# A graph-attention layer on eight cores: v from two weight columns, own contexts first, whole words from the second block on, the dots split

**Profile.** The page is one execution under the profiler, slowest core; times in us unless marked ns, Lnnn a source line. Parts: engine busy times, 40 slices in busy tenths (PEclk is TensorE's granted clock), DMA queues, the critical chain, the costliest instruction groups (busy, mean ns, idle before and its releaser), DMA issues.

```text
span 204.7 us, 4303 instructions; the slowest of 8 cores (202.6 to 204.7 us)
## 1 busy us (share of the span) xinstructions
PE 180.2 (88%) x1578; PEld 154.1 (75%) x1578; DVE 175.0 (85%) x464; ACT 124.6 (61%) x251; POOL 7.3 (4%) x22
## 2 busy tenths in 40 slices
PE   0667489999999999999999999998999899999920
PEld 0324378888888888888888888886888687888810
DVE  2089999989898989898989798987989697999870
ACT  2047487293948575766575675839493766567480
POOL 2000000000000000000000000000000000000470
PEclk9999999999999999999999999999999999999996
DMA  5999999999999999999999999999999999950033
GB/s 87 289 335 308 363 319 335 354 338 344 335 346 315 352 330 354 320 315 319 318 359 343 343 331 343 335 339 331 353 327 344 323 352 295 327 207 2 3 112 104
DMA packets 10393, 60.63 MB, mean 296 GB/s; under 512 B 1280, under 2 KB 1536, under 8 KB 4352
## 3 DMA queue, kind: packets, MB, share of 16 engines
q1 hardware_dynamic: 10368, 60.30, 88.6%
HBM read 59.25 MB, written 1.05 MB: 295 GB/s over the span
## 4 chain that ended last, share of the span: by engine, by line
DVE 37%; DMA 34%; PE 10%; ACT 7%; issue 7%; SPq 2%; POOLq 0%; POOL 0%; DVEq 0%
DMA adjacency_words<-in_adj 30%; DVE adjacency_words L691 14%; DVE dot_products L629 12%; ACT adjacency_words L487 5%; DMA context_ring<-in_ctx 4%; DVE x_pairs L683 4%; PE accumulators L364 4%; PE accumulators L365 3%; PE accumulators L368 3%; DVE adjacency_words L730 2%; SPq L238 1%; DVE row_statistics L813 1%; DVE right_clipped L649 1%; ACT x_pairs L514 1%; ACT rows_out L533 1%
## 5 line engine op out<-in xcount | busy, mean ns | idle before, releaser
L364 PE MATMUL accumulators<-x_pairs,adjacency_words 128*128 128x257 f16 x512 | 117.2, 273 | 6.0 <-DVE adjacency_words L730 2.4
L365 PE MATMUL accumulators<-x_pairs,adjacency_words 128*128 128x257 f16 x512 | 117.2, 273 | 0.0
L691 DVE SCALAR_TENSOR_TENSOR adjacency_words<-row_words,column_words,adjacency_words 128x1024 f32<-128x1024 f32 x56 | 70.5, 1279 | 8.4 <-ACT adjacency_words L487 8.4
L368 PE MATMUL accumulators<-x_pairs,adjacency_words 128*128 128x257 f16 x512 | 70.2, 273 | 0.0
L364 PEld LDWEIGHTS accumulators<-x_pairs,adjacency_words 128*128 128x128 f16 x512 | 50.1, 98 | 14.4 <-issue 4.6
L487 ACT ACTIVATE adjacency_words<-adjacency_words 128x1024 f32<-128x1024 f32 x56 | 55.9, 1045 | 3.4 <-DMA adjacency_words<-in_adj 3.3
L368 PEld LDWEIGHTS accumulators<-x_pairs,adjacency_words 128*128 128x128 f16 x512 | 50.1, 98 | 6.2
L365 PEld LDWEIGHTS accumulators<-x_pairs,adjacency_words 128*128 128x128 f16 x512 | 50.1, 98 | 6.1
L629 DVE SCALAR_TENSOR_TENSOR dot_products<-context_ring,v_right 128x512 f32<-128x512 f32 x64 | 40.5, 684 | 0.0
L524 ACT ACTIVATE squares<-x_ring 128x512 f32<-128x512 f32 x28 | 17.4, 622 | 20.4 <-DMA x_ring<-in_x 20.3
L683 DVE SCALAR_TENSOR_TENSOR x_pairs<-x_ring,x_factors_scaled,x_pairs 128x256 f16<-128x256 f32 x56 | 24.7, 481 | 0.0
(11 more groups left out here) (66 smaller groups left out, 86.8 us busy)
## 6 DMA issues: line engine op xcount, KB each, us to landing
adjacency_words<-in_adj SPq DMA_DIRECT2D x31, 1024.0 KB, 30.7
context_ring<-in_ctx SPq DMA_DIRECT2D x16, 1024.0 KB, 30.2
x_ring<-in_x SPq DMA_DIRECT2D x14, 512.0 KB, 29.5
own_x<-in_x SPq DMA_DIRECT2D x2, 512.0 KB, 13.9
adjacency_words<-in_adj SPq DMA_DIRECT2D x2, 512.0 KB, 29.2
out_rows<-rows_out SPq DMA_DIRECT2D x3, 256.0 KB, 3.2
w_common_rows<-in_w_common SPq DMA_DIRECT2D x1, 512.0 KB, 5.5
out_rows<-rows_out SPq DMA_DIRECT2D x2, 128.0 KB, 3.8
```

Source lines behind the costliest of these rows:

```text
L364: nc.tensor.matmul(ps[:, g, 0:D + 1], hi, X[:, 0, 0:D + 1], start=first, stop=False)
L365: nc.tensor.matmul(ps[:, g, 0:D + 1], lo, X[:, 0, 0:D + 1], start=False, stop=False)
L368: return nc.tensor.matmul(ps[:, g, 0:D + 1], hi, X[:, 1, 0:D + 1], start=False, stop=last)
L691: nc.vector.scalar_tensor_tensor(out=w, in0=arow[:, :], scalar=t[:, jb:jb + 1], in1=w, op0=ALU.max, op1=ALU.min).then_inc(s_word, 1)
```

**Old kernel.**

| | before |
|---|---|
| median time, three runs | 207.54 us |
| time of the profiled execution | 206.51 us |
| span of its slowest core (core 5; all cores 202.6 to 204.7) | 204.7 us |
| TensorE busy | 180.2 us (88%) |
| VectorE busy | 175.0 us (85%) |
| ScalarE busy | 124.6 us (61%) |
| read from HBM | 59.25 MB, 295 GB/s over the span |

**Reference program.**

```python
in_fts = context @ W_common.T                  # context 8192x512, W_common 256x512
left  = in_fts @ w_left  + b_left
right = in_fts @ w_right + b_right
logits = left[:, None] + right[None, :]
logits = jnp.where(logits >= 0, logits, 0.2 * logits)
logits = jnp.where(adj_tensor <= 0.0, -jnp.inf, logits)
coefs = jax.nn.softmax(logits, axis=-1)
out = _layernorm(x + relu(coefs @ x))          # x 8192x256, adj 8192x8192, all float32
```

**Change tried.** Four things change. v is formed by four products with a stationary of the two weight columns, giving a 2x512 result that is copied to SBUF and spread over the partitions by two further products with columns of the identity. The contexts of chunks 0 and 1 are fetched in halves ahead of the adjacency, the first piece is fetched block by block, and in every later chunk the next context is issued between the chunk's two pieces. The left dots of both chunks come before the first words; only block 0 is formed in halves, from block 1 on the words are whole. And the right dots of the next chunk stand in two pairs around the third word, where all four stood behind the fourth.

```diff
 # SyncE
-            load_context(0)
+            load_own_context(0, 0)
+            load_own_context(0, 1)
+            load_own_context(1, 0)
             load_x(0)
-            load_piece(0)
-            load_context(1)
+            load_own_context(1, 1)
+            sp.dma_start(ring[:, 0, 0, :], adj[0][:, 0, :]).then_inc(s_adj0, 16)
+            sp.dma_start(ring[:, 0, 1, :], adj[0][:, 1, :]).then_inc(s_adj[0], 16)
             load_piece(1)
             load_x(1)
             for c in range(1, NCH):
-                for a in range(c * PPC, (c + 1) * PPC):
-                    load_piece(a)
+                load_piece(PPC * c)
                 if c + 1 < NCH:
                     load_context(c + 1)
+                load_piece(PPC * c + 1)
+                if c + 1 < NCH:
                     load_x(c + 1)
 # TensorE
+            for h in range(HB):
+                m = nc.tensor.matmul(ps[0:2, 5, 0:CIN], wcol[:, :, h], W[:, h, :], start=(h == 0), stop=(h == HB - 1))
+            m.then_inc(s_v2, 1)
+            pe.wait_ge(s_id, 2)
+            pe.wait_ge(s_vrows, 1)
             for c in range(2):
-                pe.wait_ge(s_wrep, c + 1)
-                for h in range(HB):
-                    m = nc.tensor.matmul(ps[:, 6 + c, 0:CIN], wrep[:, c, h, :], W[:, h, :], start=(h == 0),
-                                         stop=(h == HB - 1))
-                m.then_inc(s_v, 1)
+                nc.tensor.matmul(ps[:, 6 + c, 0:CIN], ident[0:2, c:c + 1].broadcast_to([2, P]), vrows[:, :], start=True,
+                                 stop=True).then_inc(s_v, 1)
...
-            pe.wait_ge(s_arow, 2)
-            for pair in range(CB // 2):
-                for jb in (2 * pair, 2 * pair + 1):
-                    x_high_ready(jb)
-                    pe.wait_ge(s_half, jb + 1)
-                    high_half(jb, range(GB))
-                    if jb == CB - 2:
-                        repeat_rows(1)
-                for jb in (2 * pair, 2 * pair + 1):
-                    low_half(jb, range(GB))
+            x_high_ready(0)
+            pe.wait_ge(s_half, 1)
+            high_half(0, range(GB))
             pe.wait_ge(s_arow, 4)
-            for jb in range(CB):
-                pe.wait_ge(s_word, jb + 1)
-                block(jb, range(GB, G)).then_inc(s_mm, 1)
-            for jb in range(CB, JB - CB):
+            pe.wait_ge(s_word, 1)
+            high_half(0, range(GB, G))
+            low_half(0, range(G)).then_inc(s_mm, 1)
+            for jb in range(1, JB - CB):
 # VectorE, behind v
             dve.wait_ge(s_v, 1)
-            left_dots(0)
+            left_dots(0, 0)
+            dve.wait_ge(s_vr, 1)
+            right_dots(0, range(HALF))
+            left_dots(0, 1)
             left_terms(0)
-            dve.wait_ge(s_vr, 1)
-            right_dots(0, range(2))
+            right_dots(0, range(HALF, CB))
+            clip(0)
             row_words(0)
-            right_dots(0, range(2, CB))
-            clip(0)
-            row_words_high(0)
+            left_dots(1, 0)
+            left_dots(1, 1)
+            left_terms(1)
+            within(0)
             pack(0)
+            row_words(1)
...
             half_words(0, 0)
-            half_words(0, 1)
-            low(0, (0, 1))
-            left_dots(1)
-            half_words(0, 2)
-            left_terms(1)
-            half_words(0, 3)
-            low(0, (2, 3))
-            row_words(1)
-            right_dots(1, range(CB - 1))
+            row_words_high(1)
             dve.wait_ge(s_arow, 4)
             half_words(1, 0)
-            half_words(1, 1)
-            right_dots(1, range(CB - 1, CB))
+            low(0, (0,))
+            words(1)
+            low(0, (1, 2))
+            words(2)
+            low(0, (3,))
+            right_dots(1, range(HALF))
+            words(3)
+            right_dots(1, range(HALF, CB))
             clip(1)
-            half_words(1, 2)
-            half_words(1, 3)
+            within(1)
             for c in range(1, NCH - 1):
                 pack(c)
                 words(c * CB)
                 low(c, (0, 1))
                 words(c * CB + 1)
                 low(c, (2, 3))
+                right_dots(c + 1, range(HALF))
                 words(c * CB + 2)
+                right_dots(c + 1, range(HALF, CB))
+                clip(c + 1)
                 words(c * CB + 3)
-                if c + 1 < NCH:
-                    right_dots(c + 1)
-                    clip(c + 1)
+                within(c + 1)
```

More of the change, by code:

```diff
@@ L43, in build @@
     HB = HID // P
+    HALF = CB // 2
     NP = adj.shape[0]
@@ L89, in build @@
         djunk = sb("dot_products", [P, 4, CIN])
+        ljunk = sb("left_dot_products", [P, 4, CIN])
         sjunk = sb("squares", [P, 2, 2 * D])
@@ L92, in build @@
         wsmall = sb("weight_vectors_and_biases", [P, 2 * HB + 2])
-        wrep = sb("weight_vectors_repeated", [P, 2, HB, P])
+        vrows = sb("v_rows", [2, CIN])
         ident = sb("identity", [P, P])
@@ L146, in build @@
         s_id = sem("identity_steps")
-        s_wrep = sem("weight_vectors_repeated_ready")
+        s_v2 = sem("v_rows_multiplied")
+        s_vrows = sem("v_rows_copied")
+        s_cfirst = [sem(f"first_half_of_own_context_in{k}") for k in range(OWN)]
+        s_adj0 = sem("first_adjacency_block_in")
         s_v = sem("v_ready")
@@ L258, in _, with load_own_context @@
             sp.dma_start(W[:, :, :], w_common.rearrange("(p h) k -> p h k", p=P)).then_inc(s_w, 16)
-            load_context(0)
+            def load_own_context(c, h):
+                done = s_ctx[c] if h else s_cfirst[c]
+                rows = slice(h * HALF, (h + 1) * HALF)
+                sp.dma_start(cring[:, c, rows, :], ctx_in[c][:, rows, :]).then_inc(done, 16)
+            load_own_context(0, 0)
+            load_own_context(0, 1)
+            load_own_context(1, 0)
             load_x(0)
-            load_piece(0)
-            load_context(1)
+            load_own_context(1, 1)
+            sp.dma_start(ring[:, 0, 0, :], adj[0][:, 0, :]).then_inc(s_adj0, 16)
+            sp.dma_start(ring[:, 0, 1, :], adj[0][:, 1, :]).then_inc(s_adj[0], 16)
             load_piece(1)
@@ L335, in warm_up @@
                     nc.tensor.matmul(ps[:, 0, :], warm[:, 0:P], warm[:, :], start=True, stop=True)
+            pe.wait_ge(s_wc, 16)
             pe.wait_ge(s_w, 16)
-            for c in range(2):
-                pe.wait_ge(s_wrep, c + 1)
-                for h in range(HB):
-                    m = nc.tensor.matmul(ps[:, 6 + c, 0:CIN], wrep[:, c, h, :], W[:, h, :], start=(h == 0),
-                                         stop=(h == HB - 1))
-                m.then_inc(s_v, 1)
+            for h in range(HB):
[3 more added lines that the diff above has]
+            pe.wait_ge(s_vrows, 1)
+            for c in range(2):
+                nc.tensor.matmul(ps[:, 6 + c, 0:CIN], ident[0:2, c:c + 1].broadcast_to([2, P]), vrows[:, :], start=True,
+                                 stop=True).then_inc(s_v, 1)
             def repeat_rows(h):
@@ L360, in _ @@
             warm_up(FILL)
+            pe.wait_ge(s_arow, 2)
+            repeat_rows(1)
             def times_high(g, hi, lo, X, first):
@@ L487, in keep, with keep_first @@
                     nc.scalar.activation(piece(jb), piece(jb), ACT.Relu, scale=KEEP).then_inc(s_keep, 1)
+            def keep_first(h):
+                if h == 0:
+                    act.wait_ge(s_adj0, 16)
+                w = piece(0)[:, h * BANK:(h + 1) * BANK]
+                nc.scalar.activation(w, w, ACT.Relu, scale=KEEP).then_inc(s_keep0, 1)
             def keep_block(jb):
-                act.wait_ge(s_adj[jb // PB], 16)
-                nc.scalar.activation(piece(jb), piece(jb), ACT.Relu, scale=KEEP).then_inc(s_keep0, 1)
+                act.wait_ge(s_adj[jb // PB % NAB], 16)
+                nc.scalar.activation(piece(jb), piece(jb), ACT.Relu, scale=KEEP).then_inc(s_keep, 1)
             def keep_last(jb, h):
@@ L560, in row_words_low @@
                 nc.scalar.activation(arow16[:, h * BANK:(h + 1) * BANK, 0], ps[:, 5, :], ACT.Copy).then_inc(s_arow, 1)
+            row_exponentials(0)
+            exponentials(0)
+            row_words_high(0)
+            row_words_low(0)
             squares(0)
-            row_exponentials(0)
-            keep_block(0)
+            keep_first(0)
+            row_exponentials(1)
+            high(0, (0,))
+            keep_first(1)
+            row_words_low(1)
+            high(0, (1,))
             keep_block(1)
-            exponentials(0)
-            row_words_low(0)
-            high(0)
+            high(0, (2, 3))
             keep_block(2)
             keep_block(3)
-            row_exponentials(1)
-            row_words_low(1)
-            row_words_high(1)
             squares(1)
-            keep(PPC)
             for c in range(1, NCH):
@@ L579, in _ @@
                 exponentials(c)
-                if 1 < c < NCH - 1:
+                if c < NCH - 1:
```

(47 more changed lines are left out.)

**Outcome.** The kernel now needs 1.2% more time.

The changed kernel takes 209.84 us (median of four runs, 209.34 to 210.28) against 207.47 us of the kernel before on the same chip: a ratio of 1.0116, with a 95% interval of 1.0087 to 1.0144. It is slower by 2.4 us. The profiled execution took 209.73 us; its slowest core is core 1, with a span of 208.0 us.

A forecast was written before the change was run, and what follows sets the result against it. The prediction took the adjacency stream to bound the kernel in its late, steady blocks. 207.5 us plus 0.9 us for the later second piece, rounded down for slack, gave 208.2 us, with a range of 206.7 to 209.3 us.

The forecast's parts named there:

- That the stream bounds the end: Late steady blocks: the adjacency transfers set the pace, DMA share nine tenths or more from 5 to 179 us; TensorE needs less.
- The later second piece: Last full chunk: second piece lands about 6.2 us behind the first, its products start at 180.3 against 179.4 us, costing 0.9 us.
- slack that the piece "may keep": Sum of the forecast: 207.5 + 0.9 us, rounded down to 208.2 us for slack the second piece may keep.
- no byte is saved, so the first piece of the last full chunk should still land near 171.5 us: Late stream: unchanged bytes leave that piece's landing near 171.5 us, where ScalarE's mask waited for it before at 171.56 us.
- The start on TensorE: First blocks: block 0 starts near 22 instead of 19 us, block 4 near 34.5 against 33.80 us; this does not set the end.
- Half of the 5.17 us of products that form v: Kernel start: the change removes half of these 5.17 us, but adds a copy and two more products behind them.
- VectorE's first left dot: Kernel start: the left v that it needs comes about 0.6 us later, at some 11.2 us.

**Why the prediction was wrong.**

The main cause: this kernel ends when its transfer stream lets it, and the change made the stream deliver the pieces that end it later, in two ways of about equal size. Fetching the own contexts and the first piece in halves costs about 0.5%: on one chip the changed kernel stands at 1.0091 of the kernel before, and with only these loads put back whole at 1.0039, 1.1 us less. With the new start kept, but the old order of transfers and dots in the later chunks, another chip showed 1.0029, so the halves may cost as little as 0.6 us. The rest, about 0.8 us, is put down to the next context between a chunk's two pieces: the kernel with whole first loads but with the new order of transfers and dots stands at 1.0037 and 1.0039 on two chips. That share is what remains and was not measured alone: no run puts the new order with the split dots into the kernel before. On the chip of the result the whole was 2.4 us, where 0.7 us had been forecast; its parts were measured on two other chips, and on the one that also timed the changed kernel the whole was 1.9 us.

Point by point:

- **That the stream bounds the end** held. The DMA share stays at nine tenths or more until about 182 us in the changed kernel (179 us before), and TensorE's late start did not show on another chip: with 3.19 us of clears ahead of the first dots in the kernel before, the time was 1.0001 of it (0.9962 to 1.0039).
- **The later second piece** held in kind and nearly in size. Forecast were 6.2 us between the two pieces of a chunk and 0.9 us on the end; with whole first loads the slowest core showed 6.22 us, and the time was 0.8 us above the kernel before. In the changed kernel's own profile the gap was 6.91 us. I then rounded 0.9 down to 0.7 for slack that the piece "may keep"; nothing in the runs shows such slack.
- **The step that failed** is "no byte is saved, so the first piece of the last full chunk should still land near 171.5 us". It landed at 172.95 us on the slowest core, and the median start of its mask over the cores moved from 170.8 to 172.4 us. The bytes are the same, but not when they come: 3.12 MB had been moved by 15 us instead of 3.57 MB (medians over the cores), and the lag was still 0.49 MB at 175 us, some 1.5 us at 335 GB/s. I read the start of the diff for when VectorE and TensorE could begin, and not for what the halves do to a stream that has no slack to make up for them. That term was set to zero; it measured 1.1 us beside the kernel with whole loads. Not all of the first chip's lag is explained by it: there the lag shrank to 0.21 MB at 20 us and grew again to 0.62 MB at 60 us, while with the halves and without them on one chip it stayed between 0.2 and 0.3 MB from 20 us on. What made it grow stays open.
- **The start on TensorE** was missed in size: block 0 was forecast near 22 us and block 4 near 34.5 us, and on the slowest core they began at 24.39 and 37.01 us. Half of the 5.17 us of products that form v was to go, but 3.57 us stayed: the four that are left took 1,010 to 1,057 ns each, while the eight before took up to 1,219 ns, the first ones the longest, at a median of 664 ns. So VectorE's first left dot came at 12.58 us, where 11.2 us had been forecast, and the rest of the miss lies on VectorE's way from there to the words. TensorE's granted clock of 0.50 from 16 to 24 us explains little of it: VectorE waited 0.42 us for the row words made from the rows that TensorE repeated then, and core 5, at 1.00 from 8 to 40 us, began block 4 at 38.21 us. The late start cost the end little because the slowest cores wait for the stream later anyhow: core 1 waited 2.3 us between 40 and 190 us.

It may not have been quite free on the chip of the result. Core 5 of the changed kernel waited for nothing in the stretch from 40 to 190 us, which reads, in busy us of PE, PEld, DVE, ACT and POOL,

```profile
40.00:190.00 150.00, 150.00 (x1366) 133.34 (x1364) 141.82 (x349) 100.17 (x202) 0.00 (x0) 1.00 0.95 319
```

and its span is 205.8 us, against 204.7 us of the same core before, which was the slowest there; core 7 waited for 0.04 us. So if the stream had kept its pace, the late start would have been the next limit, some 1.1 us above. That is an argument from one trace; no run on that chip tests it.

The chain of waits after the change must be read with care on this point. It runs through TensorE from 37 us to 113.6 us without a gap, then into a 66 us stretch of adjacency transfers; TensorE frees a slot of the ring, and the transfer is issued then. That looks as if the late start of TensorE set the end. But a transfer landed some 30 us after its issue (the profile's median for adjacency pieces is 30.7 us), behind what was queued ahead of it, so an issue a few us later need not move the landing, and the delayed start alone left the time where it was.

Two more things stay open. The halves change the size of a transfer (0.5 for 1 MiB), its rows (4 for 8 KiB) and the number of issues, and no run separates these; SyncE, which issues them, was not behind, since on core 1 it had issued 2.5 MiB by 5.4 us, when some 0.5 MB had moved. And with the order alone put into the kernel before, the time was 1.0096 of it, more than the order's share in the changed kernel. With all four dots still behind the fourth word, the late piece held up the words, these the dots, and these the next chunk's masks, which on all eight cores no longer waited for their own transfer. By the traces the split dots keep the new order from that delay; no run changes the dots alone, and by 175 us the stream of that run was also 0.3 MB behind the run with whole first loads.

**What to carry to other kernels.**

Where the DMA queues are busy from the start to the last load, every byte that comes late in the first 15 us may still be late at the end: judge a change of the start by the MB moved by a given time as well as by when the engines can begin. And the place of a transfer in the order is worth what the consumer of the transfer behind it can wait: put a bulk load where the next needed piece has the most slack, and count the gap in MB over the measured GB/s. A late compute start can be free in such a kernel, up to the time that the engine waits for the stream later on; measure it with a delay and nothing else, on the chip of the result.

**What the runs showed of the hardware.**

Halving the first 1 MiB transfers lowered the rate while they ran. With only these loads changed, on one chip, the medians over the cores were 219.5 GB/s with halves against 287.5 with whole loads from 5 to 10 us and 291 against 301.5 from 10 to 15 us, while the busy share of the DMA engines differed far less (0.93 against 0.98, and 0.97 in both). From 15 to 20 us they were 366.5 against 327.5 GB/s, which won back half of the lag. The Trainium skill's page "DMA: Bandwidth & Descriptors", section Bandwidth, advises to batch transfers to at least 1 MiB; the direction agrees with the 219.5 against 287.5 GB/s.

The granted clock does not account for every slow product of TensorE. In the changed kernel the products that spread v over the partitions took 3.75 us on cores 2, 5 and 7 and 1.95 us on the other five, with a granted clock of 1.00 from 8 to 16 us on the three.

The same kernel took 207.5, 210.9 and 210.1 us on three chips. On the first it moved 57.26 MB by 175 us; on the second its copy with the delayed start moved 56.4 MB. The chips differ by more than the change does, so times of two chips cannot be compared.
